# Graph attention layer: the destination scores of a tile from one float32 product instead of three bf16 products

### What does this kernel compute?

```python
h = relu(layernorm(x))                                  # [12500, 32]
xl = einsum('ni,nio->no', h, hetero_w[node_type]) + hetero_b[node_type]
ete = lrelu(edge_type_emb[edge_type])
eae = lrelu(edge_attr @ edge_attr_w)
x_i, x_j = xl[dst], xl[src]
alpha = lrelu(concatenate([x_i, x_j, ete, eae]) @ att_w)
amax = segment_max(alpha, dst)
alpha = exp(alpha - amax[dst]); denom = segment_sum(alpha, dst)
alpha = alpha / (denom[dst] + 1e-16)
msg = concatenate([x_j, eae]) @ lin_w * alpha
out = x + segment_sum(msg, dst)
```

### Which lines change?

The table `s_dst` is kept as one float32 tile instead of three bf16 parts, so the split of the set-up goes. Each tile takes one float32 product instead of three accumulated bf16 products. The one-hot has to be float32 as well; it is twice the size and is written in three operations (tiles 0 to 11, 12 to 23, 24) to three places in memory, from the same bf16 digits.

```diff
+PART_AT = (0, 12, 24, T)
...
-        s_rest = sb("s_rest", [P, LO])
-        s_dst = sb("s_dst", [P, 3, LO], bf16)
+        s_dst = sb("s_dst", [P, LO])
...
-        onehot = sb("onehot", [P, T * P], bf16)
+        onehot = sb("onehot", [P, -(-EPP // 2)])
+        onehot_last = sb("onehot_last", [P, (T - PART_AT[2]) * P])
...
+        onehot_parts = [onehot[:, 0:PART_AT[1] * P], dst_f[:, NG * TSM * P // 2 + U * TSM * P // 2:][:, 0:PART_AT[1] * P], onehot_last[:]]
...
-                    for k in range(3):
-                        last = nc.tensor.matmul(ps_pick[:, g % 2, j * LO:(j + 1) * LO],
-                                                onehot[0:KD, t * P:(t + 1) * P], s_dst[0:KD, k, :],
-                                                start=(k == 0), stop=(k == 2))
+                    k = t // PART_AT[1]
+                    at = (t - PART_AT[k]) * P
+                    last = nc.tensor.matmul(ps_pick[:, g % 2, j * LO:(j + 1) * LO],
+                                            onehot_parts[k][0:KD, at:at + P], s_dst[0:KD, :],
+                                            start=True, stop=True)
...
-            done(v.tensor_copy(s_dst[:, 0, :], s_full[:]))
-            done(v.tensor_tensor(s_rest[:], s_full[:], s_dst[:, 0, :], ALU.subtract))
-            done(v.tensor_copy(s_dst[:, 1, :], s_rest[:]))
-            done(v.tensor_tensor(s_rest[:], s_rest[:], s_dst[:, 1, :], ALU.subtract))
-            done(v.tensor_copy(s_dst[:, 2, :], s_rest[:]))
-            v.tensor_tensor(s_dst[:, 0, :], s_dst[:, 0, :], out_of[:], ALU.add).then_inc(s_parts, 1)
+            v.tensor_tensor(s_dst[:], s_full[:], out_of[:], ALU.add).then_inc(s_parts, 1)
...
-                v.tensor_scalar(onehot[0:KD, :], hib_sb[u][0:KD, :], row_code[0:KD, :], None, ALU.is_equal).then_inc(
-                    onehot_ready, 1)
+                for k, part_of_it in enumerate(onehot_parts):
+                    tiles = slice(PART_AT[k] * P, PART_AT[k + 1] * P)
+                    last = v.tensor_scalar(part_of_it[0:KD, :], hib_sb[u][0:KD, tiles], row_code[0:KD, :], None,
+                                           ALU.is_equal)
+                last.then_inc(onehot_ready, 1)
```

More of the change, by code:

```diff
@@ L151, in gnn_kernel @@
         rows = [sb(f"rows{u}", [P, T, RW]) for u in range(U)]
-        onehot = sb("onehot", [P, T * P], bf16)
+        onehot = sb("onehot", [P, -(-EPP // 2)])
+        onehot_last = sb("onehot_last", [P, (T - PART_AT[2]) * P])
         digit_i = node_buf[:, 0:EPP].bitcast(i32)
-        digit_b = [onehot[:, 0:EPP], *(b[:, 0:EPP] for b in hib_sb[1:])]
+        digit_b = [onehot[:].bitcast(bf16)[:, 0:EPP], *(b[:, 0:EPP] for b in hib_sb[1:])]
         type_i = h[:].rearrange("p n f -> p (n f)")[:, 0:EPP].bitcast(i32)
```

### What did one profiled run look like?

How to read it: one execution, slowest core, us unless ns; L and a number is a source line. 1 busy time by engine, 2 the same in 40 slices (tenths; PEclk the granted TensorE clock), 3 DMA queues, 4 the chain that set the end, 5 groups by cost and what they waited for, 6 DMA issues and landing times.

```text
span 4135.1 us, 56817 instructions
## 1 busy us (share of the span) xinstructions
PE 2452.2 (59%) x17363; PEld 1581.6 (38%) x17363; DVE 2317.7 (56%) x6272; ACT 877.4 (21%) x2080; POOL 3089.9 (75%) x2993
## 2 busy tenths in 40 slices
PE   5476666666566666566665665665656656656610
PEld 4243434434344334343343443433434434434300
DVE  5765555555565555555555555555555555555535
ACT  2122222222221221221221222222222222122100
POOL 0777777777777777777777777777777777777757
PEclk9687777777777777777777787887877777777755
DMA  5433223223222232232232322322322223223122
GB/s 158 130 73 72 58 58 72 58 58 72 58 66 64 58 72 58 58 72 58 60 70 58 68 62 58 72 58 58 72 58 67 63 58 71 59 58 72 27 59 71
DMA packets 194062, 275.80 MB, mean 67 GB/s; under 512 B 78284, under 2 KB 149310, under 8 KB 193152
## 3 DMA queue, kind: packets, MB, share of 16 engines
q0 software_dynamic: 96768, 59.05, 13.0%
q1 hardware_dynamic: 72864, 150.69, 12.1%
q10 hardware_dynamic: 24288, 64.79, 4.3%
HBM read 202.07 MB, written 72.22 MB: 66 GB/s over the span
## 4 chain that ended last, share of the span: by engine, by line
POOL 65%; issue 21%; PE 6%; DVE 4%; DMA 2%; POOLq 1%; SPq 0%; ACT 0%; DVEq 0%; ACTq 0%
POOL gath L489 63%; PE ps_misc L692 3%; POOL hib L529 1%; DMA gath<-table_dram,meta 1%; PE ps_pick L704 1%; DVE node_buf L1144 1%; PE ps_misc L659 1%; PE ps_msg L736 1%; POOL hi_f L529 0%; POOL dst_f L529 0%; PE ps_attr L713 0%; POOL node_buf L529 0%; POOLq L486 0%; DMA dst_f<-dst_rows_in 0%; DMA rlast_i<-row_last_in 0%
## 5 line engine op out<-in xcount | busy, mean ns | idle before, releaser
L489 POOL DMA_INDIRECT gath<-table_dram,meta x2875 | 2979.2, 1036 | 975.7 <-issue 867.2
L692 PE MATMUL ps_misc<-parts,dst_f 128*128 128x462 bf16 x5250 | 1337.3, 421 | 353.1 <-DVE h L1052 345.2
L692 PEld LDWEIGHTS ps_misc<-parts,dst_f 128*128 128x128 bf16 x5250 | 569.1, 111 | 1048.3 <-DVE h L1052 364.4
L704 PE MATMUL ps_pick<-s_dst,onehot 122*128 122x128 bf16 x9375 | 758.2, 248 | 28.0 <-DVE dscore L1065 14.6
L1112 DVE TENSOR_TENSOR node_buf<-gath,ps_msg 128x495 f32<-128x495 f32 x125 | 83.7, 670 | 1199.2 <-DMA gath<-table_dram,meta 1199.2
L704 PEld LDWEIGHTS ps_pick<-s_dst,onehot 122*128 122x128 bf16 x9375 | 691.7, 114 | 84.7 <-DVE dscore L1065 42.7
L747 PE MATMUL ps_msg<-hi_f 128*128 128x98 bf16 x625 | 70.2, 272 | 1031.0 <-DVE node_buf L1114 1031.0
L1065 DVE TENSOR_REDUCE dscore<-ps_pick 128x4 f32<-128x512 f32 x875 | 535.6, 628 | 105.4 <-PE ps_pick L704 102.0
L589 ACT ACTIVATE wts<-args 128x50 f32<-128x50 f32 x125 | 30.7, 246 | 2586.9 <-DVE args L1131 2586.9
L747 PEld LDWEIGHTS ps_msg<-hi_f 128*128 128x128 bf16 x625 | 47.1, 127 | 1082.8 <-issue 1082.0
L1031 DVE TENSOR_SCALAR dst_f<-dst_f,part_group 128x128 bf16<-128x128 f16 x1750 | 308.2, 276 | 0.8 <-DMA dst_f<-sel_code_dram 0.8
(11 more groups left out here) (230 smaller groups left out, 1360.3 us busy)
## 6 DMA issues: line engine op xcount, KB each, us to landing
hib<-digit_dram SPq DMA_DIRECT2D x125, 612.5 KB
rows_dram<-rows ACTq DMA_DIRECT2D x125, 437.5 KB
gath<-table_dram,meta POOLq DMA_INDIRECT x2875
attr<-edge_attr_t_in SPq DMA_DIRECT2D x125, 200.0 KB
hib<-digit_dram SPq DMA_DIRECT2D x250, 50.0 KB
rows_dram<-gath ACTq DMA_DIRECT2D x1, 8575.0 KB, 50.2
dst_f<-sel_code_dram SPq DMA_DIRECT2D x125, 64.0 KB
hib<-digit_dram SPq DMA_DIRECT2D x250, 25.0 KB
```

The costliest lines, as they stand in the source:

```text
L489: nc.gpsimd.indirect_dma_start(gath[u][:, t, :], None, table_dram, bass.IndirectOffsetOnAxis(ap=meta_sb[u][:, t:t + 1], axis=0)).then_inc( ...
L692: last = nc.tensor.matmul(ps_sel[:, j % 2, 0:VW * GN], sel_onehot[:, g, j * P:(j + 1) * P], parts[:, k, g, :], start=(g == 0 and k == 0), ...
L704: last = nc.tensor.matmul(ps_pick[:, g % 2, j * LO:(j + 1) * LO], onehot[0:KD, t * P:(t + 1) * P], s_dst[0:KD, k, :], start=(k == 0), stop ...
```

### What were the times without the change?

| | |
|---|---|
| time, median of 3 runs | 4134.22 us (4132.96 to 4136.78) |
| profiled execution, its own time / span of its profile | 4136.92 us / 4135.1 us |
| TensorE matmul busy | 2452.2 us (59%) |
| VectorE busy | 2317.7 us (56%) |
| ScalarE busy | 877.4 us (21%) |
| GpSimd busy | 3089.9 us (75%) |
| chain that ended last | GpSimd 65%, issue 21%, TensorE 6%, VectorE 4% |

### What did the forecast say?

The prediction took GpSimd's gather issues to bound the loop: 4134 us before, + 31 for issues stretched by the longer one-hot write, - 2 for the set-up, gave 4163 us, range 4115 to 4225; slower by over 0.2% had chance 0.67.

### Did it help?

Change in run time: +0.38%.

The changed kernel takes 4149.02 us (median of 8 runs, 4145.8 to 4153.31) against 4133.77 us (8 runs, 4131.16 to 4136.78): ratio 1.0038, 95% interval 1.0027 to 1.0049. The change makes the kernel slower by some 15 us. Two more executions of the changed kernel lie outside these eight: the profiled one took 4144.77 us, less than any of them (its span is 4142.9 us), and one took 4157.04 us. The median of all ten is the same.

A forecast was written before the change was run, and what follows sets the result against it.

The forecast's parts named there:

- Work on TensorE and VectorE: In the chunk loop: free until it fills VectorE's idle gap, 9.6 us a chunk, unless it stretches a gather issue.
- The float32 product: On TensorE, each tile: one float32 product takes 0.243 us, as do the three bf16 products; worth 0.
- The one-hot write: On VectorE, each chunk: three float32 writes of about 0.9 + 0.9 + 0.1 us, 0.9 us more, inside the gap.
- The strongest way to the other side: One-hot write at one element a cycle doesn't hold up GpSimd: 4063 us; faster by over 0.2% had chance 0.2.
- The loss of the issues: On GpSimd, gather issues meeting the one-hot write: about 0.55 us a chunk lost before, 0.8 after, +31 us.
- If GpSimd can't get in between two writes: On GpSimd, at the one-hot writes: the whole 0.9 us is lost, +112 us, 4245 us; no chance given.
- Five small vector operations less in the set-up: In the set-up, on VectorE: at some 0.4 us each (an estimate), they give back about 2 us.

### Why was the prediction right?

It said slower, 4163 us, within 4115 to 4225 us; measured were 4149 us. The direction and the mechanism held; the loss came out at half of the forecast, 15 us for 29, because one term of the sum was twice too large.

The main cause: GpSimd, which issues 2875 gathers back to back, sets the pace, and an issue that meets a long one-hot write of VectorE is held up by it. Three float32 writes of 2.14 us together hold it up more than one bf16 write of 1.04 us: summed over the timelines 81.4 us against 66.1 us, +15.3 us, beside +15.3 us in the medians. That the two agree so well is partly luck. The profiled execution of the changed kernel itself gained only 7.8 us of span, because it began its gathers 2.1 us earlier and the other issues and gaps gave back 5.4 us (3.2 of them at the scan). And with the old write and float32 products the stretch at the writes was 74 us, 8 more than before, at an unchanged time: such a sum moves with the moments at which write and issue meet. The cause itself rests on four variants. With the float32 write and the old bf16 products the kernel took 4149.6 us, with the float32 products and the old bf16 write 4131.3 us, against 4133.1 us before. With the bf16 write cut to one tile in 25 it took 4066.0 us, and with the float32 write in 25 short operations 4082.4 us. The page "SBUF — State Buffer" of the Trainium skill, in its section "SBUF: two separate sides", says that a VectorE operation in a two-port mode locks GpSimd out until it ends, and names the writing of DMA descriptors as a victim. The traces agree in part: a held issue goes on once the write has ended, but it loses less than the whole write, 0.20 to 0.82 us of the 1.04 us before, by where in the issue the write starts. In which mode these writes ran, no trace says.

The timelines show more of how the hold works. In the kernel before, the held issue ends either about 0.12 us after the write does (78 chunks) or about 0.82 us after it (47 chunks), and never in between. An issue takes 0.94 us, so it looks as if it needs something that the write withholds at two moments only, some 0.13 us after its start and some 0.12 us before its end. That is read from starts and ends of issues; the profile shows nothing inside one.

Point by point:

- Work on TensorE and VectorE was said to be free until it fills VectorE's wait for the gathers. Right. The float32 products took 272 us more of TensorE than the bf16 ones and cost nothing. VectorE's slack went from 1199 to 1119 us, and with 25 short writes it fell to 617 us while the time fell too.
- The float32 product was said to take 0.243 us of TensorE a tile, as much as the three bf16 products. Wrong, and harmless: it took 1030 / 3125 = 0.330 us. The scaling of the 165-column product by its columns held: at full clock 16 product records (8 tiles) took 1.95 us, 0.244 us a tile. What failed was the comparison: 0.243 us for float32 came from rows at full clock, and 0.243 us for bf16 was a mean over stretches at both clocks. Like with like, 24 bf16 records (8 tiles) took 1.50 us at full clock, 0.188 us a tile; right after the wait for the gathers, at half clock, it was 3.68 us for float32 against 2.76 us. A third of the tiles, 8 of 25, are worked off there. The price of the term stayed 0 because the gap had room.
- The one-hot write was put at 0.9 + 0.9 + 0.1 us, from a cast between a 32-bit and a 16-bit type. Nearly right: 1.02, 1.01 and 0.28 us for one, each starting about 0.08 us before the last one ends. The strongest way to the other side, a slower write that holds up nothing, didn't come.
- The loss of the issues was put at 0.55 us a chunk before and 0.8 us after, +31 us. This is the mis-sized term: 0.53 us before was right, after it was 0.65 us, so +0.12 us a chunk, +15 us in all. The prediction took the second write's share to come on top of what one write cost before. In 99 of the 125 chunks a single issue meets both long writes. It ends 0.12 us after the second one, and the first write alone would have let it end 0.82 us after that write: so the second write costs 0.23 us (an estimate from these two ends), much as forecast. But the first one costs only 0.44 us in these chunks, not 0.53, for it meets the issue at other moments; in the chunk whose timeline is shown it is 0.35 + 0.24 us. In the other 26 chunks two issues lose 0.19 and 0.38 us.
- If GpSimd can't get in between two writes, the forecast was +112 us. It didn't happen, and 25 short writes showed that the getting in between is real: they keep VectorE more than twice as long and stretch the issues by 16.9 us only.
- Five small vector operations less in the set-up were said to give back about 2 us. No run shows it. The gathers began 2.1 us earlier in the profiled execution, but the old split ran at 141.4 to 143.2 us, when GpSimd had been issuing since 103 us, and a variant that keeps the split began them at 99.4 us.

What is left open is the spread: the eight runs of the changed kernel span 7.5 us (all ten 12.3 us), the four with the float32 write and bf16 products 14.4 us, the kernel before 6.4 us in 13 runs, but the four with short writes only 1.7 us and the four with hardly any write 2.6 us. The cost of a long write hangs on the moment at which it meets an issue (0.59 us in one chunk, 1.02 us in another), so a drift of that moment would make such a spread; that was argued from the timelines and not tried. Nor is it shown which property of the new write matters most, its type, its length or its being in three parts, beyond that 25 short parts cost far less.

### What carries over to other kernels?

Idle time of VectorE isn't free when GpSimd issues indirect gathers back to back: look at the issue that overlaps each long VectorE operation and compare it with its neighbours. Here one operation of 1.04 us in a 9.6 us idle gap cost 0.53 us a chunk, 67 us in all, and cutting the longer float32 writes into 128-column pieces took the kernel from 4149 to 4082 us although VectorE worked more. Nobody tried the same cut on the bf16 write of the kernel before. Expect the price of a hold to depend on where in the issue the operation starts, and compare whole timelines before trusting one chunk. Judge a change of type by what it does to the length of single operations next to the bounding engine, before counting products.

### What did the runs show of the hardware that was not expected?

TensorE's granted clock over the span rose from 0.745 to 0.807 with the change. The float32 products have a part in it: with them and the old bf16 write it was 0.770 to 0.799 in the runs, with the float32 write and the old products 0.738 to 0.748, and 0.736 to 0.754 in the kernel before on the same chip. Why the products without the new write don't reach 0.807 stays open. The stretches after the wait for the gathers show where, in the kernel before and then in the kernel after (PE, PEld, DVE, ACT and POOL busy, granted clock, DMA share, GB/s):

```profile
2028.60:2031.90 3.30, 3.13 (x29) 2.89 (x29) 3.13 (x14) 1.84 (x5) 2.62 (x3) 0.50 0.15 16
2031.90:2034.60 2.70, 0.00 (x0) 0.00 (x0) 2.64 (x3) 0.53 (x1) 2.40 (x2) 0.50 0.09 6
2034.60:2038.00 3.40, 3.37 (x11) 1.43 (x12) 3.39 (x11) 2.79 (x7) 2.49 (x4) 0.60 0.76 178
```

```profile
2027.40:2031.50 4.10, 4.05 (x21) 3.85 (x21) 3.94 (x14) 1.84 (x5) 3.43 (x3) 0.53 0.13 13
2031.50:2033.40 1.90, 0.02 (x1) 0.03 (x2) 1.87 (x3) 0.58 (x1) 1.61 (x1) 1.00 0.09 9
2033.40:2037.50 4.10, 4.10 (x22) 2.12 (x23) 4.08 (x15) 3.49 (x10) 2.97 (x4) 1.00 0.80 218
```

Before, TensorE worked 3.1 us at half clock (1.2 GHz), was idle for 2.8 us, and began the selection products still at half clock. After, it worked 4.1 us, the clock rose to full (2.4 GHz) at about the end of that work and stayed up over a shorter gap, and the 21 selection products ran at full clock: 4.27 us in this chunk against 5.57 us in the one shown of before. Over the run the selection products fell from 1337 to 1160 us, and VectorE's wait for them from 243 to 102 us. So a costlier product on TensorE came with a higher clock that gave back two thirds of its own price, 178 of 272 us of TensorE's busy time. None of it reached the end of a kernel that GpSimd bounds.
